# FP4 unpacking of a decoder layer: rows scaled on ScalarE, two tiles in the setup, a new order of the turns

## The chip, the cores and the metric

One Trainium2 chip, of which the program uses one core. The metric is the device time of one execution in microseconds, as the median of several runs. The engines are TensorE (PE for matmuls, PEld for its weight loads), VectorE (DVE), ScalarE (ACT), GpSimd (POOL) and SyncE (SP, which issues transfers). Each has its own instruction stream, works through it in order, and waits on semaphores for the others.

## The reference

A pre-norm decoder layer on x of 16 sequences x 128 tokens x 512 features: self-attention, cross-attention, and a feed-forward part whose weights are stored as 4-bit values.

```python
x = x + self_attention(layernorm(x), Wqkv_w, Wqkv_b)      # 16 heads of 32, rotary, causal
x = x + cross_attention(layernorm(x), ctx)                # 32 query heads on 8 key heads of 16
x = x + ffn(layernorm(x), gate_up_packed, gate_up_scales, down_packed, down_scales)

def dequant_fp4(packed, scales, group):                   # 8 values in an int32, 128 inputs share a scale
    vals = LUT[(w[:, :, None] >> shifts) & 15].reshape(out_f, in_p * 8)
    return vals * repeat(scales.T, group, axis=1)
def ffn(x, ...):                                          # hidden size I = 1408
    gate, up = split(x @ w_gu.T);  y = (silu(gate) * up) @ w_down.T
    return y / sqrt(mean(y * y) + 1e-6)
```

## The kernel before, in words

The program is three blocks, each a set of five hand-written instruction streams; a block ends when all five have ended.

**Setup.** SyncE loads constants, scales, the first packed words, the projection weights, x and ctx. TensorE transposes the scales and the weights in twelve units; for each, ScalarE writes the high fp16 part (L236) and VectorE the low part (L250).

**Attention.** A software pipeline of 19 turns, written out by `pe_turn`, `dve_turn`, `act_turn`, `pool_turn` and `sp_turn`. Turn t projects sequence t (q, k and v in that order; `project` takes a part, a PSUM bank and k-tiles), computes the self-attention of a = t - 1, normalises c = t - 2 and takes its cross-attention scores, and finishes the cross-attention of d = t - 3. Turns 0 to 3 and 15 to 18 are written out; turns 4 to 14 are one hardware loop. The order of the work in a turn is the order of these functions. Self maxima (`self_max`, L695) and cross maxima (`cross_max`, L703) are reduced by VectorE from PSUM banks; the rows of maxima go through TensorE, ScalarE and a transfer (`shift_row`, `shift_rows`) into the stacked queries. In turns 16 to 18 there is nothing to project, and `extra_z` gives three, three and two of the first eight normalised inputs of the feed-forward stage (`next_z1` and `dve_low` on VectorE, `pe_transposed`, `act_high`).

**Unpacking.** The feed-forward weights are eleven tiles of 128 hidden units, in six batches of two (the last has one), unpacked beside the attention in the turns named by `BATCH_TURNS` = 0, 1, 2, 15, 16, 17. In such a turn VectorE makes fp16 bit patterns out of the packed words in four steps (`unpack(k)`, L721 to L726: magnitude, sign, and their OR into `code`), one step each at four places of the turn, and scales the down rows (`down_rows(w)`, L735: four instructions for a tile, into `dn_rows`). TensorE transposes the codes (L446) and the rows (L438), and ScalarE copies them to `v_gu` (L917, L934) and `w_down` (L928, L936). SyncE loads the next batch's words once the last sign step has read the old ones.

**Before the turns.** VectorE normalises sequence 0 and then writes a row of ones with a memset (L1040); TensorE waits for that row and three GpSimd memsets ahead of its first transposes (L458).

**Feed-forward.** Four groups of four sequences, each over eleven tiles (L1195 and on).

## Time and profile before

| | us |
|---|---|
| median of 3 runs (lowest, highest) | 824.02 (821.91, 825.15) |
| the profiled execution | 824.46 |
| its span | 822.7 |
| setup, to the first transposes of turn 0 | 26.3 |
| turns 0, 1, 2, 3 | 18.06, 22.21, 27.82, 24.68 |
| a turn of the loop (11 of them) | about 24.66 |
| turns 15, 16, 17 | 30.85, 32.28, 29.61 |
| turn 18 and the feed-forward stage | about 339 |

Over the span TensorE is busy for 725.4 us (88%), VectorE 620.2 (75%), ScalarE 433.9 (53%) and GpSimd 317.7 (39%). The stages differ: read a stage by its own row of the table of windows, where the busy time of each engine stands beside the length, and then by the timeline of that stretch, where the brackets say how long an engine stood idle and what released it. The granted TensorE clock is 1.00 at its full level and 0.5 at the lower one; a window's figure is the mean.

### The profile page before, as it was taken

Reading aid. Unit: us, or ns where it says so; the run is one execution under the profiler, and the core shown is the slowest. Engines: PE = TensorE matmul, PEld = TensorE weight load, DVE = VectorE, ACT = ScalarE, POOL = GpSimd, SP = SyncE. Lnnn points to the kernel's source line nnn. Section 1 sums busy time; section 2 is a strip of 40 time slices with the busy share of each in tenths; the row PEclk is TensorE's granted clock in tenths of the full one; section 3 lists DMA queues with packets and bytes.
Section 4 is the critical chain, followed back from the end, with each engine's and each line's share of the span. In section 5 each row is a group of like instructions: output and inputs, shape, how many; then the busy total and the mean of one; then the engine's idle time right before and its main releaser. Section 6 shows DMA issues by size and latency. Waiting matters only on the chain. (4 is left out here: it accounts for less than half of the span.)

```text
span 822.7 us, 16810 instructions
## 1 busy us (share of the span) xinstructions
PE 725.4 (88%) x5774; PEld 413.0 (50%) x5774; DVE 620.2 (75%) x1021; ACT 433.9 (53%) x683; POOL 317.7 (39%) x345
## 2 busy tenths in 40 slices
PE   4577999999999999999877538889999899999997
PEld 3244655555555555555445213224454445455576
DVE  4798887778887778887897755999866886677641
ACT  3144756666656666656565434774445344544521
POOL 0233342444443444443341213994333433344321
PEclk9799999999999999999998658999999899999999
DMA  8600000000000000000000000000000100010011
GB/s 283 200 11 1 12 3 2 1 1 0 1 1 0 1 1 0 1 1 0 5 8 7 0 0 2 1 0 2 1 1 1 52 0 1 1 51 2 1 65 38
DMA packets 17337, 15.54 MB, mean 19 GB/s; under 512 B 10751, under 2 KB 11018, under 8 KB 17294
## 3 DMA queue, kind: packets, MB, share of 16 engines
q1 hardware_dynamic: 17294, 14.98, 5.7%
q8 instruction: 25, 0.41, 0.2%
q14 instruction: 18, 0.15, 0.1%
HBM read 10.59 MB, written 4.19 MB: 18 GB/s over the span
## 5 line engine op out<-in xcount | busy, mean ns | idle before, releaser
L1195 PE MATMUL bank<-w_high,v_gu 128*128 128x512 f16 x352 | 139.0, 395 | 17.7 <-DVE gate L1245 7.5
L1245 DVE SCALAR_TENSOR_TENSOR gate<-bank,s_gu,gate 128x512 f32<-128x512 f32 x132 | 97.8, 742 | 54.9 <-PE bank L1196 51.7
L1196 PE MATMUL bank<-w_low,v_gu 128*128 128x512 f16 x352 | 137.3, 390 | 0.0
L703 DVE TENSOR_REDUCE xneg_max<-bank 128x8 f32<-128x1024 f32 x64 | 78.3, 1223 | 13.2 <-PE bank L416 12.5
L1345 POOL TENSOR_TENSOR up_last<-up,up_last 128x512 f32<-128x512 f32 x44 | 56.4, 1281 | 79.6 <-ACT up_last L1280 70.8
L1195 PEld LDWEIGHTS bank<-w_high,v_gu 128*128 128x128 f16 x352 | 34.7, 98 | 98.8 <-issue 29.2
L860 ACT ACTIVATE xprob<-bank 128x1024 f32<-128x1024 f32 x64 | 65.6, 1025 | 33.3 <-PE bank L423 33.3
L1335 POOL TENSOR_TENSOR h<-gate,up_last 128x512 f32<-128x512 f32 x44 | 60.4, 1372 | 45.5 <-ACT gate L1285 44.7
L1280 ACT ACTIVATE up_last<-bank,s_gu 128x512 f32<-128x512 f32 x44 | 30.3, 688 | 89.3 <-PE bank L1196 89.3
L371 PE MATMUL bank<-w_high,z_high 128*128 128x512 f16 x192 | 74.1, 386 | 1.5 <-DVE z_low L744 1.5
L373 PE MATMUL bank<-w_high,z_low 128*128 128x512 f16 x192 | 73.7, 384 | 0.0
L372 PE MATMUL bank<-w_low,z_high 128*128 128x512 f16 x192 | 73.6, 383 | 0.0
L1160 PE MATMUL bank<-wd_high,h_high 128*128 128x512 f32 x132 | 72.7, 551 | 0.0
L659 POOL TENSOR_TENSOR rstd<-var,neg_half 128x1 f32<-128x1 f32 x40 | 23.5, 587 | 118.4 <-DVE var L621 118.4
L960 POOL TENSOR_TENSOR by_sin<-qk,cst 128x256 f32<-128x256 f32 x64 | 46.0, 739 | 58.9 <-DVE qk L671 58.7
L1245 DVE SCALAR_TENSOR_TENSOR up<-bank,s_gu,up 128x512 f32<-128x512 f32 x88 | 65.1, 739 | 0.4 <-PE bank L1196 0.2
L695 DVE TENSOR_REDUCE neg_max<-bank 128x4 f32<-128x512 f32 x64 | 42.4, 686 | 23.7 <-PE bank L387 23.7
L855 ACT ACTIVATE prob<-bank 128x512 f32<-128x512 f32 x64 | 36.4, 597 | 41.2 <-PE bank L395 41.2
L1280 ACT ACTIVATE gate<-bank,s_gu 128x512 f32<-128x512 f32 x44 | 30.3, 688 | 45.2 <-PE bank L1196 37.7
L1221 DVE TENSOR_TENSOR h_low<-h,h_high 128x512 fp32r<-128x512 f32 (+1 forms) x44 | 51.6, 1174 | 1.9 <-ACT h_high L1275 1.8
L1162 PE MATMUL bank<-wd_high,h_low 128*128 128x512 f32 x132 | 52.8, 400 | 0.0
L1161 PE MATMUL bank<-wd_low,h_high 128*128 128x512 f32 x132 | 52.3, 396 | 0.0
(145 smaller groups left out, 1604.9 us busy)
## 6 DMA issues: line engine op xcount, KB each, us to landing
out<-ctx_all SPq DMA_DIRECT2D x16, 256.0 KB, 2.1
x_all<-in_x SPq DMA_DIRECT2D x1, 3584.0 KB, 20.8
raw_w<-in_L_attn_Wqkv_w SPq DMA_DIRECT2D x3, 1024.0 KB, 8.7
bias<-in_L_attn_Wqkv_b SPq DMA_DIRECT2D x1, 768.0 KB, 12.5
words<-in_L_ffn_gate_up_packed SPq DMA_DIRECT2D x11, 64.0 KB, 2.2
x_all<-in_x SPq DMA_DIRECT2D x1, 512.0 KB, 11.7
xq_stack<-xmax_rows SPq DMA_DIRECT2D x32, 4.0 KB, 1.8
words<-in_L_ffn_down_packed SPq DMA_DIRECT2D x11, 32.0 KB, 2.3
```

The costliest lines, as they stand in the source:

```text
L371: nc.tensor.matmul(bank[:], z1_high[:, k, :], w_high[:, k, cols], start=(k == 0), stop=False)
L372: nc.tensor.matmul(bank[:], z1_high[:, k, :], w_low[:, k, cols], start=False, stop=False)
L373: last = nc.tensor.matmul(bank[:], z1_low[:, k, :], w_high[:, k, cols], start=False, stop=(k == KD - 1))
L703: nc.vector.tensor_reduce(xneg_max[:].rearrange("p (u h) -> p u h", u=2)[:, :, XG * j:XG * (j + 1)], x01[:].rearrange("p (u g k) -> p u g ...
L860: nc.scalar.activation(xprob[:, j::4].rearrange("p u g q -> p u (g q)"), x01[:].rearrange("p (u n) -> p u n", u=2), ACT.Exp).then_inc(a4_a ...
L1160: nc.tensor.matmul(banks[b_y + c][:], h_high[:, i, tokens], wd_high[:, i, :], start=(i == 0), stop=False)
L1195: nc.tensor.matmul(unit_bank(n, m)[:], values, z_high[:, n % 2, g, :], start=True, stop=False)
L1196: nc.tensor.matmul(unit_bank(n, m)[:], values, z_low[:, n % 2, g, :], start=False, stop=True).then_inc(t_pe.sem, 1)
L1245: nc.vector.scalar_tensor_tensor(acc[:, slot, :], unit_bank(n, m)[:], s_gu[:, w * IT:(w + 1) * IT, :][:, it, g:g + 1], acc[:, slot, :], AL ...
L1280: nc.scalar.activation(acc, unit_bank(n, m)[:], ACT.Copy, scale=s_gu[:, (m % 2) * IT:(m % 2 + 1) * IT, :][:, it, m // 2:m // 2 + 1]).then_ ...
L1335: nc.gpsimd.tensor_tensor(h[:, slot, :], gate[:, slot, :], up_last[:, slot, :], ALU.mult).then_inc(h_pool.sem, 1)
L1345: nc.gpsimd.tensor_tensor(up_last[:, slot, :], up[:, slot, :], up_last[:, slot, :], ALU.add).then_inc(t_pool.sem, 1)
```

## The change

The unpacking is rearranged, and with it the order of all turns.

- The four code steps become one function, `codes`, that a turn calls in one block (VectorE, between the second self maximum, or what stands there, and the query bias).
- The down rows are scaled by ScalarE (`down_rows`, an activation with a per-partition scale); the constant factor is folded into `s_dn` in the setup.
- The first batch is loaded on ScalarE's queue and unpacked in the setup, with buffers of its own (`rows0`, `magnitude0`, `sign0`); SyncE loads the second batch there, behind a wait for the last sign step and ahead of the loads of the other x and of ctx. The others follow in turns 0, 1, 2, 3 and 15: two tiles each, and one in turn 15. Turns 16 and 17 have none.
- The row of ones is written by ScalarE at the head of the attention block.
- The order in the turns is new on every engine: on TensorE the first key tile stands ahead of the query tiles, and the last one ahead of the values; the `extra_z` inputs come earlier; GpSimd adds the cross-attention to x ahead of the keys' low part.

Cut to its core:

```diff
@@ setup @@
+            @block.scalar
+                load_words(act, 0)
+                act.wait_ge(*w_dve.after(0, "s_dn"))
+                for w in range(2):
+                    down_rows(rows0, w, w).then_inc(w_act.sem, 1)
+                for w in range(2):
+                    act.wait_ge(*w_pe.after(0, f"gu{w}"))
+                    nc.scalar.mul(v_gu[:, w]..., banks16[2 + w], FP4_UNIT)
+                for w in range(2):
+                    act.wait_ge(*w_pe.after(0, f"down{w}"))
+                    nc.scalar.copy(w_down[:, w, :], banks[w][:])
                 for u in range(12):
...
+            @block.vector, ahead of s_gu
+                dve.wait_ge(loaded["words"], i_words(0))
+                codes(dve, 0, magnitude0, sign0, w_dve)
...
+            @block.sync
-                load_words(sp, 0)
...
                 sp.dma_start(bias[:], ...)
+                sp.wait_ge(*w_dve.after(0, "sign3"))
+                load_words(sp, 1)
                 sp.dma_start(x_all[:, X_FIRST:, :], ...)
                 sp.dma_start(ctx_all[:], ...)
@@ helpers @@
+        def down_rows(rows, w, tile):
+            for n in range(KD):
+                last = nc.scalar.activation(rows[:, w, n, :].rearrange("p (l k) -> p k l", k=4),
+                                            code[:, w, 2 * KD + n].bitcast(F16), ACT.Copy, scale=s_dn[:, tile, n:n + 1])
+            return last
-        BATCH_TURNS = (0, 1, 2, NB - 1, NB, NB + 1)
+        BATCH_TURNS = (-1, 0, 1, 2, 3, NB - 1)
@@ before the turns @@
-                nc.vector.memset(k_stack[3 * HD:3 * HD + 1, :, :], 1.0).then_inc(pads_zeroed, 1)
+                nc.scalar.activation(k_stack[3 * HD:3 * HD + 1, :, :], bc(ident[3 * HD:3 * HD + 1, :], 1, NH),
+                                     ACT.Copy, bias=1.0, scale=0.0).then_inc(pads_zeroed, 1)
@@ pe_turn, the new order (waits left out) @@
+            cross_scores_t(0); project(1, q1, (0,)); [extra z 0]; self_scores(0); self_scores(1); cross_scores_t(1)
+            project(0, q0, (0,)); project(0, q0, (1,)); self_scores(2); cross_scores_t(2)
+            project(0, q0, (2,)); project(0, q0, (3,), "q"); cross_scores_t(3)
             cross_queries(0); self_scores(3); cross_queries(1)
+            [extra z 1]; cross_sums(); project(1, q1, (1,)); [transpose of the self maxima]; project(1, q1, (2,))
+            [transposes of xo_t]; cross_keys(); [extra z 2]; down_transposes(0); project(1, q1, (3,), "k")
+            project(2, q0, (0,)); gate_up_transposes(0); self_scores_t(0); down_transposes(1)
+            cross_scores(0); self_scores_t(1); project(2, q0, (1,)); self_scores_t(2); cross_scores(1)
+            self_scores_t(3); project(2, q0, (2,)); gate_up_transposes(1); cross_scores(2)
             [sums and denominators of the self-attention]; cross_scores(3)
+            project(2, q0, (3,), "v"); [transposes of den_t and o_t]
@@ dve_turn @@
-            unpack(0) ... unpack(3), down_rows(0), down_rows(1) at six places
+            next_z1(zs[0]) at the head of the turn
             self_max(0)
+            dve_low(zs[0])
             self_max(1)
+            codes(dve, batch(t), magnitude, sign, u_dve)
             add_bias(0, "q", q0)
+            next_z1(zs[1])
             self_max(2); self_max(3)
             copy to xq_stack; cosines(0, "q")
+            dve_low(zs[1]); next_z1(zs[2])
             dve_stats(t + 1)
+            rotated("q")
             inv2, att2
+            add_bias(1, "k", q1); cross_max(0)
             dve_scale(t + 1)
             cross_max(1); cosines(1, "k")
+            dve_low(zs[2])
             cross_max(2); rotated("k"); cross_max(3); inv1, att1; v
@@ act_turn @@
             xmax_rows, z_high
-            xk16 copies
             k_copy(0); cross_exp(0)
+            act_high(zs[0])
             k_copy(1); cross_exp(1); xq16 copy; cross_exp(2)
+            xk16 copies
             cross_exp(3)
+            act_high(zs[1])
             xq_stack copy
+            down_rows(dn_rows, 0, ...) behind code3
             xo_t, max_rows
+            down_rows(dn_rows, 1, ...)
             xk_stack
+            act_high(zs[2]); w_down of tile 0
             q16; self_exp(0); self_exp(1)
+            v_gu of tile 0
             self_exp(2); self_exp(3)
+            w_down, v_gu of tile 1
             o_t, den_t, k16
```

## Rows read from the trace of the kernel before

**Rows 1.** Page: span; words' loads: engine, count, KB each, us to landing
```profile
span 822.7 us, 16810 instructions
...
words<-in_L_ffn_gate_up_packed SPq DMA_DIRECT2D x11, 64.0 KB, 2.2
```
**Rows 2.** Windows by turn: from:to, length, busy time (instructions) per engine, clock, DMA
```profile
26.30:44.36 18.06, 12.91 (x64) 6.12 (x65) 14.76 (x32) 4.68 (x7) 4.83 (x6) 0.85 0.38 105
...
66.57:94.39 27.82, 21.97 (x260) 14.10 (x259) 26.70 (x49) 13.95 (x22) 10.31 (x12) 1.00 0.05 9
...
193.46:218.11 24.65, 24.32 (x268) 14.13 (x268) 19.65 (x34) 15.64 (x23) 10.45 (x14) 1.00 0.00 1
...
390.64:421.49 30.85, 27.65 (x292) 16.30 (x291) 27.46 (x50) 18.80 (x27) 10.85 (x13) 0.94 0.05 8
421.49:453.77 32.28, 22.51 (x264) 15.14 (x263) 27.51 (x57) 17.44 (x27) 8.19 (x10) 0.84 0.03 5
453.77:483.38 29.61, 14.46 (x109) 7.95 (x109) 22.72 (x46) 11.10 (x16) 8.54 (x11) 0.64 0.00 0
```
**Rows 3.** Timeline, VectorE, turn 0: start, duration, line, operation, operands, count [idle, releaser]
```profile
28.73 0.35 DVE L721 TENSOR_SCALAR magnitude<-words 128x768 uint16<-128x768 uint16 x1
...
29.98 0.36 DVE L721 TENSOR_SCALAR magnitude<-words 128x768 uint16<-128x768 uint16 x1
...
38.31 0.93 DVE L735 TENSOR_SCALAR dn_rows<-code,s_dn 128x128 f32<-128x128 f16 x4
```
**Rows 4.** Timeline, head of turn 15: VectorE, GpSimd and TensorE
```profile
391.99 1.16 DVE L721 TENSOR_SCALAR magnitude<-words 128x768 uint16<-128x768 uint16 x1
393.07 1.41 DVE L722 TENSOR_SCALAR sign<-words 128x768 uint16<-128x768 uint16 x1
...
392.89 1.38 POOL L1000 TENSOR_TENSOR x_all<-x_all,att 128x512 f32 x1
...
395.93 0.62 PE L379 MATMUL bank<-cst,k 128*96 128x128 f16 x8 [3.07 <-DVE z_low L744]
```
**Rows 5.** Timeline, loop turn 193.46 to 218.11: TensorE, VectorE and GpSimd
```profile
210.16 0.40 PE L416 MATMUL bank<-xk_stack,xq_stack 64*128 64x128 f16 x8
...
212.13 0.40 PE L416 MATMUL bank<-xk_stack,xq_stack 64*128 64x128 f16 x8
...
216.75 1.23 DVE L703 TENSOR_REDUCE xneg_max<-bank 128x8 f32<-128x1024 f32 x1 [0.39 <-PE bank L416]
...
200.80 1.16 POOL L979 TENSOR_TENSOR xq<-z,xq 128x512 f16<-128x512 f32 x1 [2.79 <-ACT xq L891]
```
**Rows 6.** Timeline, ScalarE: casts, copies from PSUM, and a copy with a scale
```profile
194.87 0.50 ACT L877 CAST xk<-ctx_all 128x128 f16 x2
...
36.62 1.02 ACT L917 ACTIVATE v_gu<-bank 128x1024 f16<-128x1024 f16 x1 [8.53 <-PE bank L446]
...
39.99 0.58 ACT L928 COPY w_down<-bank 128x512 f32<-128x512 f32 x1 [1.41 <-PE bank L438]
...
503.66 0.69 ACT L1280 ACTIVATE up<-bank,s_gu 128x512 f32<-128x512 f32 x1
```
**Rows 7.** Timeline, end of the setup and head of turn 0: VectorE and TensorE
```profile
14.87 5.68 DVE L250 SCALAR_TENSOR_TENSOR w_low<-bank,w_high 128x512 f16<-128x512 f32 x9 [0.16 <-ACT w_high L236]
...
24.47 1.76 DVE L1040 MEMSET k_stack<- 1x2048 f16 x1 [0.48 <-issue]
...
26.30 1.12 PE L458 MATMUL bank<-cst,z 128*128 128x128 f32 x4 [7.43 <-DVE k_stack L1040]
```
**Rows 8.** Timeline, VectorE, turn 16: one z, from its statistics to its end
```profile
449.95 0.68 DVE L616 BATCH_NORM_STATS2 st<-x_all 128x6 f32<-128x512 f32 x1
...
451.85 0.73 DVE L628 TENSOR_SCALAR z<-x_all,mv,rstd 128x512 f32<-128x512 f32 x1 [0.74 <-POOL rstd L659]
```
**Rows 9.** Timeline, TensorE, end of turn 17
```profile
482.34 1.08 PE L643 MATMUL bank<-cst,z 128*128 128x128 f32 x4 [2.88 <-DVE z L628]
```
**Rows 10.** Timeline, TensorE, turn 15: transposes of one tile's codes
```profile
410.37 0.61 PE L446 MATMUL bank<-cst,code 128*128 128x128 f16 x8
```

More of the change, by code:

```diff
@@ L97, with __init__ @@
     AHEAD = 3
-    def __init__(self, sem, names, ahead=AHEAD, unit=1):
+    def __init__(self, sem, names, ahead=AHEAD, unit=1, first=0):
         self.sem = sem
@@ L103, in __init__ @@
         self.unit = unit
+        self.first = first
         assert len(set(self.names)) == len(self.names)
@@ L109, in after @@
     def after(self, b, name):
-        count = (b + self.ahead) * len(self.names) + self.names.index(name) + 1
+        count = (b - self.first + self.ahead) * len(self.names) + self.names.index(name) + 1
         return self.sem, count * self.unit
@@ L219, in _ @@
                 last.then_inc(w_pe.sem, 1)
+                pe.wait_ge(*w_dve.after(0, "code3"))
+                for w in range(2):
+                    for n in range(2 * KD):
+                        last = nc.tensor.transpose(banks16[2 + w][:, n * P:(n + 1) * P],
+                                                   code[:, w, n].rearrange("p k l -> p (k l)").bitcast(F16), ident16)
+                    last.then_inc(w_pe.sem, 1)
+                pe.wait_ge(*w_dve.after(0, "s_dn"))
+                for w in range(2):
+                    pe.wait_ge(*w_act.after(0, f"rows{w}"))
+                    for n in range(KD):
+                        last = nc.tensor.transpose(banks[w][:, n * P:(n + 1) * P], rows0[:, w, n, :], ident)
+                    last.then_inc(w_pe.sem, 1)
                 for u in range(12):
@@ L507, in pe_turn @@
                 cross_scores_t(3)
-            if zs[0] is not None:
-                pe.wait_ge(*a1_dve.after(NB - 1, "bv"))
-                pe.wait_ge(*l_dve.after(zs[0] - 1, "low"))
-                pe_transposed(pe, zs[0], z1, q0)
             if exists(c):
@@ L522, in pe_turn @@
                 cross_queries(1, t0_16)
+            if zs[1] is not None:
+                pe.wait_ge(*l_dve.after(zs[1] - 1, "low"))
+                pe_transposed(pe, zs[1], z1, q0)
             if exists(d):
@@ L754, in dve_turn @@
                 q_copy(1, t1_16)
-            if batch(t) is not None:
-                unpack(1)
             if exists(c):
@@ L774, in dve_turn @@
                 self_max(3)
-            if batch(t) is not None:
-                unpack(3)
             if exists(c):
@@ L871, in act_turn @@
                 nc.scalar.copy(z1_high[:].rearrange("p k q -> p (k q)"), t0[:]).then_inc(a1_act.sem, 1)
-            if exists(c):
-                if isinstance(c, int) and c == 0:
-                    act.wait_ge(loaded["ctx"], 16)
-                act.wait_ge(*a3_pe.after(c - 1, "ks"))
-                for s in (0, 1):
-                    last = nc.scalar.copy(xk16[:, :, s, :].rearrange("p (j u) d -> p j u d", u=2),
-                                          ctx_all[:, c, :].rearrange("p (u j d) -> p j u d", u=2, d=XD))
-                last.then_inc(a3_act.sem, 1)
             if exists(a):
@@ L893, in act_turn @@
                 cross_exp(2)
+            if exists(c):
+                if isinstance(c, int) and c == 0:
+                    act.wait_ge(loaded["ctx"], 16)
+                act.wait_ge(*a3_pe.after(c - 1, "ks"))
+                for s in (0, 1):
+                    last = nc.scalar.copy(xk16[:, :, s, :].rearrange("p (j u) d -> p j u d", u=2),
+                                          ctx_all[:, c, :].rearrange("p (u j d) -> p j u d", u=2, d=XD))
+                last.then_inc(a3_act.sem, 1)
+            if exists(d):
                 cross_exp(3)
-            if zs[0] is not None:
-                act_high(act, zs[0], q0)
+            if zs[1] is not None:
+                act_high(act, zs[1], q0)
             if exists(c):
```

304 lines of the change are left out of this document (158 added, 146 removed).

## The prediction

> **What bounds the kernel now.** Three views, in this order. First the head of the page and the table of busy windows, cut at the starts of the turns [rows 1, 2]; the profiled execution took 824.46 us, of which 822.7 is the span. The reader is to see three kinds of stage. A loop turn is bound by TensorE: 24.32 of 24.65 us busy. Turn 2 is bound by VectorE: 26.70 of 27.82. Turns 15, 16 and 17 are bound by neither: 30.85, 32.28 and 29.61 us with TensorE at 27.65, 22.51 and 14.46, and with a granted clock below 1, while turn 17 has no projection and no self-attention left. The last two fifths of the span are the feed-forward stage, whose code the change leaves alone. Second, the timeline of VectorE next to GpSimd, to see why the late turns are long: the first two unpack instructions of turn 15 take 1.16 and 1.41 us where the same form takes 0.35 [rows 3, 4]. GpSimd is adding to x at that time. They sit ahead of z_low, so TensorE waits 3.07 us for it and runs at the lower level of its clock for a while (mean 0.94 over the turn) [rows 2, 4]. Third, the order inside a loop turn, to see what the new order can cost: the first cross-score group starts 16.70 us into the turn (210.16 less 193.46), the second 1.97 behind it, and the last cross maximum ends at 24.52 (217.98) [rows 2, 5]. Four such maxima, each waiting for its own group, end the turn almost together with TensorE's own list.
>
> **Setup, and the row of ones.** Today the memset of one partition, 1.76 us on VectorE, holds the first transposes: z is there at 23.99 (24.47 less 0.48 idle), and they start at 26.30 [rows 7]. On ScalarE the 2048 elements take at most 2.0 us (a 1024-element copy takes 1.02 [rows 6]) and lie beside VectorE's first normalisation; they are off the path if ScalarE enters the block with the others. Gain 2.25. Against that stands the unpacking of two tiles, which nothing covers. Its words land at about 6 us (an estimate, 5 to 7: four loads issued in the first 4 us, 2.2 to landing [rows 1], beside the big weight loads). The codes take four times 1.25 = 5.0 [rows 3], to 11.0; scales, 11.4. Then ScalarE does eight rows. Nearest rows: two 128-element casts in 0.50 us, so 0.25 each; a scale from a column adds up to 0.11 (0.69 with it, 0.58 without, for 512 elements); I take 0.33, 2.6 in all (2.0 to 2.9) [rows 6]. Then two copies of 1024 (2.0) and two of 512 (1.1): 17.1 [rows 6]. Only then come the twelve weight units, 0.6 on ScalarE for the first and then 0.63 each on VectorE (5.68 for nine) [rows 7]: 7.6, so VectorE ends at about 25.3 instead of 20.55 (14.87 + 5.68), 4.7 later. SyncE's wait for "sign3" also pushes the loads of x and ctx behind it by some 4 us; they are awaited only in turns 1 and 2, tens of microseconds later, but SyncE's own end of the block moves too, to about the same time as VectorE's. Net of the 2.25: turn 0 starts **2.4 later** (0 to 5).
>
> The Trainium skill, "ScalarE: Activation LUTs", Rules for kernel authors, speaks against the move of the rows: multiplications belong on VectorE, which is faster per element. Here four rows took VectorE 0.93 us undisturbed [rows 3] and would take ScalarE 1.17 by that page's instruction cost, an estimate of 4 x 0.293; the sum above has 1.3, and by the page it would be 0.3 shorter.
>
> **Turns 0 to 3.** VectorE loses the eight row instructions of each turn, about 2 x 0.93 undisturbed [rows 3], ScalarE gains 2.6 and has room (13.95 of 27.82 busy in turn 2) [rows 2]. But the four code steps are no longer spread: they stand in one block of 5.0 us between the second and third self maxima, and queued behind it are the query bias, the last two maxima and, through them, TensorE's transpose of the maxima and all behind that. In turn 0 nothing waits for the maxima, and VectorE, 14.76 of 18.06 busy [rows 2], sets its end today: without the rows (1.9 undisturbed, at most twice that, where GpSimd runs) the turn gets 1.9 to 4 shorter, 3.6 taken, as the key bias also waits less for the second tile's rows. In turn 1 TensorE reaches the transpose some 4 us before the maxima, whose 5.0 of codes stand ahead of them; the rows that no longer hold its end give back 1.9 to 2.8, and the turn gets 1.5 longer (1 to 2). Together **2.1 gained**. In turn 2, with few cross-attention groups to fill the wait, the turn still goes from VectorE's 26.7 to about 26.3: **1.7 gained** (from 28.0, with the step between turns). Turn 3 is new to unpacking: four groups of transposes at about 0.45 each (0.61 busy, of which the next covers the tail) add 1.8 to TensorE [rows 10], and one code step meets GpSimd's low part of the cross queries (1.16) [rows 5]; with 0.8 for that, **2.8 lost**.
>
> That last 0.8 rests on a stall of today: the sign step began while GpSimd's addition (392.89, 1.38) ran and ended 0.2 after it [rows 4].
>
> **The loop, eleven turns without unpacking.** The new order moves work but adds none, so TensorE's list keeps its length. Between the first and second cross-score group it has today one key tile and two groups of transposed self scores, 1.97 in all with a cross group of 0.4, so I count 0.65 for a tile and 0.45 for a self group (estimates). Now that key tile and the first self group stand before the first cross group, and a value tile that was there stands behind it: the group starts about 0.4 later; and VectorE now has the next turn's normalisation between the first and second maxima instead of before the first. Walked through with the durations of before, the third group waits 0.2 to 0.5 for the second maximum, where today it waits for nothing, and the rest of the list is as before. I take 0.3 a turn, **3.3 lost**; bounds -0.4 (all of today's waits gone, TensorE has only 0.33 idle in a turn) and +0.8.
>
> **Turn 15** has one tile, whose codes come in the middle. The 3.07 wait goes with the half clock behind it, and one tile's transposes (0.9). It becomes a loop turn with 0.95 on top, 25.75: **5.1 gained**. What is late next is the same cross maximum as in the loop.
>
> **Turns 16 and 17** lose all unpacking: 22.51 of TensorE and 27.51 of VectorE in 32.28 us, 22.72 of VectorE in 29.61 [rows 2]. In their place the normalisations of the feed-forward input come earlier, one at the start of the turn. From its statistics to its end a z takes 2.6 us of VectorE with the wait for GpSimd (449.95 to 452.58) [rows 8], so the copy of the query stack is no earlier than today; what is gained is behind it, where the second and third z no longer stand before the maxima. In turn 17 the last z holds TensorE for 2.88 [rows 9], and that goes. In both turns the end is then the first cross-score group's start and four maxima behind it, today 7.8 from start to end [rows 5]: the group starts some 17.7 and 18.8 into the turns, and they end at 25.3 and 26.0 (estimates, with each z at 2.6 and the rest as today; 2 either way): **7.0** and **3.6 gained**. **Turn 18** keeps that chain; 0.3 gained, as one normalisation less is pending at its start. The feed-forward stage starts from the same state: nothing.
>
> **Sum.** +2.4 - 2.1 - 1.7 + 2.8 + 3.3 - 5.1 - 7.0 - 3.6 - 0.3 = -11.3. From the profiled execution, 824.46, that gives 813.2; it stood 0.44 over the median of 824.02, so I forecast **812.7** for the median.
>
> **Rivals.** (a) The new order costs the loop nothing and gives back its waits: -0.4 instead of +0.3 in eleven turns, 812.7 - 7.7 = 805. For it: TensorE is 24.32 of 24.65. Against it: the first cross-score group moves back and the maxima behind it have no slack [rows 5]. (b) Turns 16 and 17 are chains already: the normalisation at the head replaces the unpacking at the head, and only half of 10.6 is gained; 812.7 + 5.3 = 818, or 821 where turn 0 also starts 5 later instead of 2.4. For it: the clock in turn 17 was 0.64, with TensorE waiting for others throughout [rows 2]. Against it: the 2.88 wait for z [rows 9]. This is also the case in which the change does little of what it says. (c) **Slower**: in the loop the first cross-score group and the normalisation both go onto the chain of maxima. Today the last maximum ends 7.82 after the group's start (217.98 less 210.16). If the group starts 0.9 later and the normalisation's 0.8 is not hidden, the turn grows by 1.5, 16.5 in eleven, against 14.6 gained elsewhere: 812.7 - 3.3 + 16.5 = 825.9, with the setup's upper bound 828. It decides from 1.33 a turn on (14.6 / 11). For it: GpSimd's products run at that time and can hold the normalisation as they held the sign step [rows 4]. Against it: the interval between the groups (about 2 us) is longer than a maximum.
>
> (d) The normalisation between the first two maxima always waits until GpSimd's running product ends, as the sign step did [rows 4], and the third group waits 0.5 behind it in each turn: 812.7 + 11 x 0.2 = 814.9. The Trainium skill, "SBUF — State Buffer", Who interferes with whom, has this as a rule: GpSimd and VectorE's two-port modes exclude one another for whole instructions, whoever comes first. By that rule the time is (d)'s; the trace agrees in turn 15, 1.41 against 0.35 us.
>
> **How the numbers follow.** Forecast 0.48, (a) 0.16, (b) 0.14, (c) 0.07, (d) 0.15. The range leaves out (c) and the end of (a): 803.5 to 821. The measurement tells about 0.5%, 4.1 us, from no change, so faster means below 819.9: the forecast, (a), (d) and a third of (b), 0.83; same, the rest of (b), 0.10; slower 0.07.
>
> **What would show it.** Cut by turns, the changed profile should have: turn 0's first transpose near 28.7; turn 3 near 27.5; loop turns of 24.8 to 25.1 whose wait is the third cross-score group's for a maximum; turn 15 without a half-clock stretch; turns 16 and 17 near 25 to 26. Wrong would be a loop turn above 25.5 or at 24.3, a setup that ends where it does now, or late turns that stay near 30 because z holds them.

## The result

The changed kernel takes 820.73 us (median of 11 runs, 818.45 to 823.17) beside 823.78 for the kernel before (11 runs, 821.91 to 826.05): a ratio of 0.9964, 95% interval 0.9950 to 0.9979. That is 3.05 us or 0.36%, inside the 0.5% that was called no change. The forecast was 812.7.

The head of its page, to stand beside [rows 1]: span, then the share of each engine.

```profile
span 818.9 us, 16806 instructions
...
PE 724.5 (88%) x5774; PEld 418.1 (51%) x5774; DVE 595.5 (73%) x976; ACT 454.4 (55%) x728; POOL 326.0 (40%) x345
```

VectorE lost 24.7 us of work (620.2 to 595.5) and ScalarE took over 20.5. The span fell by 3.8 only, so nearly all of that came off a path that did not set the time, or was given back. Where, the windows show, cut at the first transposes of each turn's z: turns 0, 1, 2, 3, a loop turn, turn 15, and 16, 17 (these from the transposes of the cross maxima, as in [rows 2]). Columns as there.

```profile
31.80:46.81 15.01, 12.70 (x64) 6.45 (x65) 10.38 (x22) 6.48 (x14) 4.89 (x6) 0.78 0.09 16
46.81:74.23 27.42, 21.70 (x208) 13.80 (x206) 17.80 (x33) 14.67 (x26) 7.55 (x8) 0.88 0.05 9
74.23:102.77 28.54, 24.05 (x260) 15.31 (x260) 23.55 (x42) 16.52 (x30) 10.01 (x12) 0.88 0.05 8
102.77:130.71 27.94, 26.01 (x293) 16.12 (x292) 25.35 (x46) 21.39 (x35) 11.28 (x14) 1.00 0.03 6
...
204.78:229.41 24.63, 24.14 (x267) 14.45 (x268) 19.33 (x34) 16.09 (x23) 11.24 (x14) 1.00 0.00 1
402.05:427.38 25.33, 24.88 (x280) 15.11 (x279) 21.33 (x41) 18.43 (x29) 9.72 (x13) 1.00 0.01 2
427.38:454.11 26.73, 19.45 (x239) 13.08 (x239) 20.20 (x38) 14.93 (x23) 7.44 (x10) 0.94 0.01 2
454.11:480.21 26.10, 12.94 (x98) 6.87 (x98) 16.02 (x31) 9.70 (x14) 6.42 (x9) 0.71 0.01 1
```

Turns 1 and 2 of the kernel before, cut in the same way, and TensorE's waits in its turn 1 for the keys and for the transpose of the maxima:

```profile
44.36:66.57 22.21, 19.01 (x207) 12.30 (x208) 19.10 (x40) 11.60 (x17) 5.83 (x7) 1.00 0.07 11
66.57:94.64 28.07, 22.22 (x260) 14.22 (x260) 26.81 (x50) 13.95 (x22) 10.56 (x12) 1.00 0.05 9
...
46.74 0.62 PE L379 MATMUL bank<-cst,k 128*96 128x128 f16 x8 [0.85 <-POOL k L956]
...
54.42 0.28 PE L530 MATMUL bank<-cst,neg_max 128*16 128x128 f32 x1 [1.04 <-DVE neg_max L695]
```

By stage, in us:

| stage | before | after | difference | predicted |
|---|---|---|---|---|
| setup, to the first transposes of turn 0 | 26.30 | 31.80 | +5.50 | +2.4 |
| turn 0 | 18.06 | 15.01 | -3.05 | -3.6 |
| turn 1 | 22.21 | 27.42 | +5.21 | +1.5 |
| turn 2 | 28.07 | 28.54 | +0.47 | -1.7 |
| turn 3 | 24.66 | 27.94 | +3.28 | +2.8 |
| eleven loop turns | 271.59 | 271.34 | -0.25 | +3.3 |
| turn 15 | 30.60 | 25.33 | -5.27 | -5.1 |
| turn 16 | 32.28 | 26.73 | -5.55 | -7.0 |
| turn 17 | 29.61 | 26.10 | -3.51 | -3.6 |
| turn 18 | 18.94 | 18.55 | -0.39 | -0.3 |

The late turns gained most of what was foreseen (14.3 of 15.7 us in turns 15 to 17). The setup and turns 1 and 2 took it back, by 9.0 us more than foreseen. Two places of the timeline show how. The setup, VectorE, ScalarE and TensorE:

```profile
9.87 0.36 DVE L210 TENSOR_SCALAR magnitude<-words 128x768 uint16<-128x768 uint16 x1 [8.76 <-DMA words<-in_L_ffn_down_packed]
...
14.94 0.23 DVE L306 TENSOR_SCALAR s_dn<-bank 128x48 f32<-128x48 f16 x1
...
15.21 2.57 ACT L219 ACTIVATE rows<-code,s_dn 128x128 f32<-128x128 f16 x8 [11.10 <-DVE s_dn L306]
17.58 1.95 ACT L288 ACTIVATE v_gu<-bank 128x1024 f16<-128x1024 f16 x2
...
31.80 1.09 PE L522 MATMUL bank<-cst,z 128*128 128x128 f32 x4 [5.22 <-DVE z L694]
```

The first code step starts at 9.87 because it waits for the words; from there on every length is near the predicted one: 5.0 us of codes (to 14.86), 2.57 for eight rows, 1.95 for two copies. Turn 1 and turn 2, VectorE and TensorE:

```profile
55.56 0.35 DVE L210 TENSOR_SCALAR magnitude<-words 128x768 uint16<-128x768 uint16 x1
...
61.06 1.28 DVE L761 TENSOR_REDUCE neg_max<-bank 128x4 f32<-128x512 f32 x2
...
50.94 1.06 PE L443 MATMUL bank<-cst,k 128*96 128x128 f16 x16 [2.63 <-POOL k L998]
...
62.40 0.38 PE L598 MATMUL bank<-cst,neg_max 128*16 128x128 f32 x1 [3.07 <-DVE neg_max L761]
...
88.20 0.38 PE L598 MATMUL bank<-cst,neg_max 128*16 128x128 f32 x1 [4.14 <-DVE neg_max L761]
88.37 0.63 PE L435 MATMUL bank<-w_high,z_high 128*128 128x512 f16 x1
...
92.99 0.38 PE L437 MATMUL bank<-w_high,z_low 128*128 128x512 f16 x1
```

The code block holds VectorE from 55.56 to 60.5, the last two self maxima come behind it, and TensorE waits 3.07 us for them in turn 1 and 4.14 in turn 2. Behind that wait the same 512-column matmul takes 0.63 instead of 0.38 until 92.99: the lower level of the clock (1.2 GHz). In the kernel before, with one code step at a time, the wait for the maxima in turn 1 was 1.04 us and the clock of the turn 1.00.

### The profile page after: what moved, and what is told of

Read it like the earlier page. It is cut to its first block and busy times, and to the rows that moved or that the text cites. A ratio compares the mean times of both kernels' runs of the same rounds, so it can differ in the third digit from the quotient of the medians.

```text
span 818.9 us, 16806 instructions
## 1 busy us (share of the span) xinstructions
PE 724.5 (88%) x5774; PEld 418.1 (51%) x5774; DVE 595.5 (73%) x976; ACT 454.4 (55%) x728; POOL 326.0 (40%) x345
## 5 line engine op out<-in xcount | busy, mean ns | idle before, releaser
L435 PE MATMUL bank<-w_high,z_high 128*128 128x512 f16 x192 | 76.0, 396 | 1.5 <-DVE z_low L782 1.5
L1002 POOL TENSOR_TENSOR by_sin<-qk,cst 128x256 f32<-128x256 f32 x64 | 50.0, 802 | 45.6 <-DVE qk L737 45.6
L725 POOL TENSOR_TENSOR rstd<-var,neg_half 128x1 f32<-128x1 f32 x40 | 28.8, 720 | 74.6 <-DVE var L687 74.6
L1239 PEld LDWEIGHTS bank<-w_low,v_gu 128*128 128x128 f16 x352 | 35.6, 101 | 23.5 <-issue 2.6
```

Of the source, the lines that this page charges most:

```text
L435: nc.tensor.matmul(bank[:], z1_high[:, k, :], w_high[:, k, cols], start=(k == 0), stop=False)
L1239: nc.tensor.matmul(unit_bank(n, m)[:], values, z_low[:, n % 2, g, :], start=False, stop=True).then_inc(t_pe.sem, 1)
```

## The experiments

Stages below are cut as in the table. Ratios are to the kernel before in the same series, with their 95% interval. That kernel's median was 823.78 us in the series of the result and 824.61, 825.00 and 823.23 in those of the experiments, so medians of different series compare to about 1 to 2 us only.

**The words ahead of the weights.** Undoes one part: who loads the first words, and when.

```
+            load_words(sp, 0)
             for part, name in enumerate(("wq", "wk", "wv")):
                 sp.dma_start(raw_w ...)
...
-            load_words(act, 0)
```

> The changed kernel, with the four transfers of the first two tiles' packed words issued by SyncE ahead of the three weight loads instead of by ScalarE beside them. Theory A (the words, issued at 0.7 to 2.8 us, land only at 9.87 us because the weights' 3 MB share the same 16 DMA engines with them): the first codes instruction starts at 6.5 to 7.5 us instead of 9.87, the first transposes of turn 0 come 2 to 3 us earlier than 31.80, and the whole is 2 to 3 us (0.3%) shorter than the changed kernel. Rival B (the words are slow by their own small pieces, or are held by something ahead of the weights): they land within 0.7 us of 9.87 and the time is that of the changed kernel. Rival C (TensorE's twelve weight units, which wait for the weights, now start later, because the weights are behind the words): words early, but turn 0 not earlier.

Measured: 816.82 us, ratio 0.990 (0.987 to 0.993). VectorE and TensorE in the setup, then turn 1:

```profile
6.29 0.36 DVE L210 TENSOR_SCALAR magnitude<-words 128x768 uint16<-128x768 uint16 x1 [5.17 <-DMA words<-in_L_ffn_down_packed]
...
28.23 1.08 PE L522 MATMUL bank<-cst,z 128*128 128x128 f32 x4 [5.23 <-DVE z L694]
...
42.74:71.72 28.98, 22.98 (x208) 14.56 (x206) 17.54 (x33) 14.67 (x26) 7.56 (x8) 0.82 0.05 8
```

Theory A: although they are issued 1.7 us later than by ScalarE, the words are there at 6.29 instead of 9.87, and turn 0 starts 3.57 earlier. B and C fall. Turn 1 took back 1.56 in this execution: its waits are about those of the changed kernel (2.64 and 3.35), its clock is lower, 0.82 instead of 0.88. By the medians the whole is 3.9 below the changed kernel, by the ratios 5.3, by the start of the feed-forward stage in the trace 1.9 (496.85 instead of 498.76).

**The block behind the fourth maximum.** Only its place in VectorE's order changes.

```
-            codes(dve, batch(t), magnitude, sign, u_dve)
             add_bias(0, "q", q0)
             next_z1(zs[1])
             self_max(2); self_max(3)
+            codes(dve, batch(t), magnitude, sign, u_dve)
```

> The changed kernel, with VectorE's block of twelve codes instructions moved from behind the second maximum of the self scores to behind the fourth. Theory A (in turns 1 and 2 the block, 5 us, stands ahead of the last two maxima, for which TensorE then waits 3.07 and 4.1 us at the transpose of the maxima): turns 1 and 2 take 24 to 25.5 us instead of 27.42 and 28.54, turn 3 about 25 instead of 27.94, and the whole is 5 to 9 us (0.6 to 1.1%) shorter. Rival B (the 5 us of VectorE come out in a later wait of the same turn, since VectorE as a whole is late): the wait at the transpose of the maxima goes, one of nearly its size appears behind it (the query bias, the rotated keys), and the whole changes by less than 2 us.

Measured: 843.27 us, ratio 1.0229 (1.0201 to 1.0258), the worst kernel of the study. TensorE in turn 0, then in turn 1:

```profile
48.17 1.12 PE L502 MATMUL bank<-cst,dn_rows 128*128 128x128 f32 x4 [6.75 <-ACT dn_rows L219]
...
65.93 0.28 PE L598 MATMUL bank<-cst,neg_max 128*16 128x128 f32 x1 [0.89 <-DVE neg_max L761]
72.69 1.09 PE L502 MATMUL bank<-cst,dn_rows 128*128 128x128 f32 x4 [5.84 <-ACT max_rows L948]
```

The wait for the maxima did fall to 0.89, as A said, but another of 5.84 took its place: the rows follow the codes, and TensorE's list has their transposes next. In turn 0 the block now also stands behind the query bias, which waits for the projection, and the turn grew from 15.01 to 22.63. Rival B had the right mechanism, and was far too small. A block of five microseconds stalls what waits for it as well as what is queued behind it.

**No unpacking in the setup.** The batches stand in turns 0 to 3, 15 and 16, and the words go by SyncE.

```
-        BATCH_TURNS = (-1, 0, 1, 2, 3, NB - 1)
+        BATCH_TURNS = (0, 1, 2, 3, NB - 1, NB)
```

> The changed kernel without the unpacking in the setup: its six batches stand in turns 0, 1, 2, 3, 15 and 16 (in turn 16 the last, single tile), in its own order of work. Theory A (the setup's unpack lies on the path from the loads to turn 0 almost whole, and a batch in turn 15 or 16 costs less than it): the first transposes of turn 0 at 24 to 24.5 us instead of 31.80, turn 15 1 us longer, turn 16 1 to 2 us longer, the whole 4 to 6 us (0.6%) shorter than the changed kernel. Rival B (a batch at the end costs in turn 16, where little covers it, what it did before, 5.5 us): setup shorter by 7.5, turns 15 and 16 longer by 7, the whole within 1 us.

Measured: 818.71 us, ratio 0.9927 (0.9898 to 0.9955). The first transposes come at 24.00, turn 15 takes 26.69 and turn 16, with one tile, 31.80 instead of 26.73. The setup's 7.8 us are back, but a single tile in turn 16 costs 5.07 and the second tile in turn 15 1.36. B's account of the turns is nearer; 2.0 us are left by the medians (820.73 less 818.71) and 3.0 by the ratios, between A's 4 to 6 and B's 1.

**The row of ones alone**, on the kernel before.

```
-                nc.vector.memset(k_stack[3 * HD:3 * HD + 1, :, :], 1.0)
+                nc.scalar.activation(k_stack[3 * HD:3 * HD + 1, :, :], bc(ident[...], 1, NH), ACT.Copy, bias=1.0, scale=0.0)
```

> The kernel before, with one edit: the row of ones is written by ScalarE ahead of its turns instead of by VectorE behind the first normalisation. Theory A (the 1.76 us memset and its handover stand on the path to the first transposes of turn 0): these at 24.0 to 24.4 us instead of 26.30, and the whole 2.0 to 2.5 us (0.27%) shorter than before. Rival B (the bias or the weights' copies release turn 0 next): 1 us or less is gained. Rival C (turn 0's later work waits for ScalarE, which starts later by the 1.9 us of the row): turn 0 longer by what the setup gained, the whole the same.

Measured: 820.94 us, ratio 0.9967 (0.9945 to 0.9988), TensorE's first transposes:

```profile
24.20 1.09 PE L458 MATMUL bank<-cst,z 128*128 128x128 f32 x4 [5.22 <-DVE z L628]
```

Theory A: 2.10 us earlier than [rows 7], and every turn behind as long as before within 0.2. By the ratios this one line is worth as much as the whole change (0.9967 and 0.9964): if the parts add, the rest of it, unpacking and order, came out at about nothing.

**The block cut in two.** Two of the four planes ahead of the first self maximum, two where the block stood, in every turn that unpacks.

```
+            codes(dve, batch(t), magnitude, sign, u_dve, (0, 1))
             self_max(0)
             dve_low(zs[0]); self_max(1)
-            codes(dve, batch(t), magnitude, sign, u_dve)
+            codes(dve, batch(t), magnitude, sign, u_dve, (2, 3))
```

> The changed kernel, with VectorE's block of twelve codes instructions cut in two: the first two planes (six instructions, 2.5 us) stand ahead of the first maximum of the self scores, where VectorE waited 1.05 and 2.14 us in turn 1, the other two where the whole block stood. Theory A (a block of 5.2 us in one piece stalls whatever stands behind it, and its time, not its place, is the loss): the wait at the transpose of the maxima falls by 2 to 2.5 us in turns 1 and 2, turn 1 takes 24.5 to 25.5 us instead of 27.42, turn 2 25.5 to 26.5 instead of 28.54, turn 3 26 to 27.5 instead of 27.94, and the whole is 4 to 7 us shorter than the changed kernel. Rival B (VectorE's sum of work sets these turns): the wait appears behind it, and the whole changes by less than 1.5 us. Rival C (the first half delays the first maxima by as much): the second pair of self scores waits for them, and the turns are as long as before the edit.

Measured: 822.33 us, ratio 0.9977 (0.9962 to 0.9992). Turns 1, 2 and 3:

```profile
48.02:71.30 23.28, 18.78 (x208) 12.17 (x206) 16.64 (x33) 14.62 (x26) 7.37 (x8) 1.00 0.06 10
71.30:99.39 28.09, 23.48 (x259) 15.40 (x260) 24.03 (x42) 15.90 (x30) 9.84 (x12) 0.94 0.05 8
99.39:130.88 31.49, 27.69 (x292) 16.45 (x292) 25.75 (x46) 21.25 (x35) 10.91 (x14) 0.95 0.03 5
```

Each theory has a turn. Turn 1 follows A, 4.14 shorter and at full clock, since VectorE stood idle ahead of the first maximum there; turn 0, whose code is the same, is 1.02 longer in this execution, so the two together are 3.12 shorter. Turn 2 hardly moves, and turn 3 grows by 3.55: with cross-attention in the turn VectorE has no idle time at that place, and the first half delays the first maxima (C). The next run shows that wait in the timeline.

**Both, the cut and the early words.** Its edits are those of the two runs above.

> The changed kernel with two edits together: the codes block cut in two as in the run above, and the words of the first two tiles issued by SyncE ahead of the weights. Theory A (the two losses are of different stages and add up): first transposes of turn 0 at 28.2 us, turns 1 to 3 4 to 6 us shorter together, the whole 6 to 9 us shorter than the changed kernel and 9 to 12 us (1.1 to 1.5%) shorter than the kernel before. Rival B (turn 1 takes back what the setup gains, as its keys come no earlier): the whole 1 us or less below the split block alone.

Measured: 818.40 us, ratio 0.9927 (0.9904 to 0.9949). The first transposes come at 28.00, turns 1 to 3 take 23.28, 28.09 and 31.50 as with the cut alone. TensorE at the third self-score group of turn 2 and of turn 3:

```profile
76.51 0.38 PE L449 MATMUL bank<-cst 128*128 128x512 f16 x1 [3.58 <-DVE neg_max L761]
...
104.89 0.59 PE L449 MATMUL bank<-cst 128*128 128x512 f16 x1 [2.99 <-DVE neg_max L761]
```

In the changed kernel that wait is 0.19 us in turn 2. The two edits add up about as A said, but the cut on its own brings nothing, so the expected 9 to 12 us below the kernel before were 6 to 6.6.

**The batches of turns 2 and 3 back in turns 16 and 17**, all else as changed.

```
-        BATCH_TURNS = (-1, 0, 1, 2, 3, NB - 1)
+        BATCH_TURNS = (-1, 0, 1, NB - 1, NB, NB + 1)
```

> The changed kernel, with the batches of turns 2 and 3 put into turns 16 and 17, as in the kernel before; the order of work, the setup and the rows on ScalarE are the changed kernel's. Theory A (the gain of turns 16 and 17 comes from the batches that left them, the loss of turns 2 and 3 from those that came): turn 2 25 us or less instead of 28.54, turn 3 24.6 instead of 27.94, turn 16 31 to 32.3 instead of 26.73, turn 17 29 to 29.6 instead of 26.10. Rival B (turns 2, 16 and 17 owe their times to the new order): turns 16 and 17 stay below 28 us with a batch in them, and turn 2 stays above 27 without one.

Measured: 823.41 us, ratio 0.9977 (0.9961 to 0.9993). Turns 2, 3 and 16:

```profile
74.40:95.59 21.19, 20.00 (x236) 12.52 (x236) 17.93 (x30) 10.96 (x18) 10.15 (x12) 1.00 0.01 2
95.59:120.22 24.63, 24.10 (x268) 14.41 (x268) 19.40 (x34) 16.03 (x23) 11.14 (x14) 1.00 0.01 2
...
418.24:454.10 35.86, 24.97 (x263) 16.73 (x264) 25.70 (x50) 20.21 (x35) 7.52 (x10) 0.81 0.03 5
```

Theory A. This run prices a batch of the new form by turn: 7.35 in turn 2 (28.54 less 21.19; 6.3 and 6.7 from its 27.52 and 27.93 with the early words and without the setup's batch), 3.3 in turn 3, 3.35 in turn 17 (29.45, one tile), 9.1 in turn 16 (35.86 less 26.73). In turn 16 the new order with the whole block is 3.6 worse than the old one with single steps. Theory A had put that turn at 32.3 at most.

**The rows back on VectorE**, in the turns.

```
             self_max(2); self_max(3)
+            rows of tile 0: nc.vector.tensor_scalar(dn_rows[:, 0, n, :] ..., code ..., s_dn ..., None, ALU.mult)
...
             cosines(0, "q")
+            rows of tile 1
@@ act_turn @@
-            down_rows(dn_rows, 0, ...)
-            down_rows(dn_rows, 1, ...)
```

> The changed kernel, with the scaling of the down rows of turns 0 to 3 and 15 put back on VectorE, behind the fourth maximum of the self scores (first tile) and behind the query's cosines (second tile); the setup's rows stay on ScalarE. Theory A (VectorE is what runs late in turns 1 to 3, and the rows, 0.93 us undisturbed for each tile, come on top there): each of turns 0 to 3 1 to 2 us longer, the whole 4 to 8 us longer than the changed kernel. Rival B (the waits of turns 1 to 3 are for the place of the block alone, and VectorE has room behind it): the whole within 1.5 us of the changed kernel, so that the move to ScalarE has brought nothing here. Rival C (ScalarE, from which 11 us of rows are taken, sets turns 0 to 3): the whole 2 us or more shorter.

Measured: 824.15 us, ratio 0.9991 (0.9973 to 1.0010). Turn 0 takes 17.17, turn 1 28.06, turn 2 29.38 and turn 3 27.98: longer by 2.16, 0.64, 0.84 and 0.04, together 3.7; the whole is 3.4 longer by the medians and 2.2 by the ratios. So the move to ScalarE does bring something, in turn 0 above all, though less than A's 4 to 8 and, outside turn 0, below A's 1 to 2 a turn.

**Places by price.** The early words, and no batch in turn 2; the last tile goes into turn 17.

```
-        BATCH_TURNS = (-1, 0, 1, 2, 3, NB - 1)
+        BATCH_TURNS = (-1, 0, 1, 3, NB - 1, NB + 1)
```

> The changed kernel with the words of the first two tiles ahead of the weights, and with the batches in the setup and in turns 0, 1, 3, 15 and 17: turn 2 has none, two tiles stand in turn 15 and the last one in turn 17. Prices of a batch from the runs before: 7.35 us in turn 2 (28.54 with it, 21.19 without), 3.3 in turn 3, 3.35 in turn 17, some 1 for a second tile in turn 15. Theory A (the price of a batch belongs to its turn): turn 2 at 21 to 21.5, turn 17 at 28 to 29.5, turn 15 at 26.3 to 26.7, the whole 2 to 4 us shorter than with the words alone ahead, near 813 to 815. Rival B (what leaves turn 2 is taken back in turn 3, whose keys and maxima come no earlier): turn 3 is 3 us or more longer, and the whole is no shorter.

Measured: 815.12 us, ratio 0.9896 (0.9877 to 0.9914). Turn 2 takes 21.37, turn 3 27.58, turn 15 27.35 and turn 17 29.09. The lengths of the turns are A's (turn 15 0.65 above its range), and turn 3 takes nothing back. A gain of the whole is not shown: it is 1.7 below the early words alone by the medians, where A gave 2 to 4, and 0.3 by the ratios, whose intervals overlap. In the traces the feed-forward stage starts 3.6 earlier (493.24 instead of 496.85), but not through the batches that moved: turn 2 is 6.15 shorter than with the early words alone, turns 15 and 17 are 2.03 and 4.37 longer. The 3.6 come from turns whose code is the same in both, turn 1 above all (26.64 instead of 28.98, at a clock of 0.94 instead of 0.82).

**The places, and the cut in turn 1 alone.**

```
+            if t in (1,): codes(dve, batch(t), magnitude, sign, u_dve, (0, 1))
             self_max(0)
             dve_low(zs[0]); self_max(1)
-            codes(dve, batch(t), magnitude, sign, u_dve)
+            codes(dve, batch(t), magnitude, sign, u_dve, (2, 3) if t in (1,) else range(4))
```

> The kernel of the places (setup, 0, 1, 3, 15, 17, words ahead of the weights), with VectorE's codes block cut in two in turn 1 alone, half of it ahead of the first self maximum. Theory A (in turn 1 VectorE idles 2 us ahead of that maximum, so half of the block fits there, the wait at the transpose of the maxima falls from 3.35 to about 1.7 us, and TensorE's clock stays whole): turn 1 at 23.3 to 24 us, turn 0 as without the cut, the whole 4 to 5.5 us shorter than with the places alone, near 809 to 811. Rival B (the keys' wait of 2.6 us at the head of turn 1 lowers the clock by itself): turn 1 above 26.

Measured: **811.38 us, ratio 0.9848 (0.9827 to 0.9869)**, the best of the study: 12 us below the kernel before and some 9 below the changed one. The page's span and turns 1 and 2:

```profile
span 806.7 us, 16806 instructions
...
42.51:66.22 23.71, 20.17 (x208) 13.21 (x206) 16.79 (x33) 14.61 (x26) 7.38 (x8) 0.93 0.06 10
66.22:87.59 21.37, 20.00 (x235) 12.50 (x236) 18.40 (x30) 10.95 (x18) 10.04 (x12) 1.00 0.01 2
```

Theory A has the wait and the turn: turn 1 is 2.9 shorter than with the places alone, the wait for the maxima is down to 0.89, and no stretch at the lower clock follows it. The whole is 3.7 shorter by the medians of one series, just under what A gave, and the intervals are apart. But the clock did not stay whole: behind the keys' wait of 2.64 TensorE ran at 1.2 GHz from 47.97 to 50.51, which makes the turn's 0.93. So rival B's mechanism is there, without its turn above 26.

**Half a block.** The code steps of planes 2 and 3 work on 32 columns of one row group in turns 1, 2, 3 and 15; the kernel leaves out the rest of those codes.

```
+                small = k > 1 and i > 1
-                nc.vector.tensor_scalar(magnitude[:, 0:n], half_words, ...)
+                nc.vector.tensor_scalar(part(magnitude[:, 0:n]), part(half_words), ...)
```

> The changed kernel, in whose batches of turns 1, 2, 3 and 15 the last two of the four planes of codes are made on one row group of 32 columns instead of on all (so those tiles hold wrong codes; the instructions, their order and their waits stay). It takes about 1.5 to 2 us of VectorE's work out of each of these turns. Theory A (a batch costs twice: by TensorE's wait for the maxima behind the block, and by the clock that TensorE loses with it): the wait at the transpose of the maxima in turn 2 falls from 4.14 to 2 to 2.6 us, the granted clock of turns 1 and 2 goes from 0.88 to 0.94 or more, and each of the two turns is 2.5 to 4.5 us shorter, more than the work taken out. Rival B (VectorE's work counts one for one): each is shorter by what was taken out, 1.5 to 2 us, at the same clock. Rival C (another chain sets these turns): less than 1 us each.

Measured: 815.72 us, ratio 0.9903 (0.9881 to 0.9924). Turns 1 and 2, and TensorE's wait in each:

```profile
47.63:71.08 23.45, 18.67 (x207) 12.25 (x206) 15.32 (x33) 14.61 (x26) 7.37 (x8) 1.00 0.06 10
71.08:97.48 26.40, 23.42 (x259) 15.13 (x260) 22.03 (x42) 16.40 (x30) 10.01 (x12) 0.94 0.05 9
...
60.78 0.28 PE L601 MATMUL bank<-cst,neg_max 128*16 128x128 f32 x1 [1.99 <-DVE neg_max L764]
...
83.53 0.28 PE L601 MATMUL bank<-cst,neg_max 128*16 128x128 f32 x1 [2.62 <-DVE neg_max L764]
```

Turn 1 lost 2.48 us of VectorE's work and 3.97 of its length, turn 2 1.52 and 2.14. Both give more than was taken out, as in theory A, with turn 2 a little below its range; the clock goes from 0.88 to 1.00 and to 0.94. In turn 2 the excess of 0.6 is TensorE's busy time (24.05 to 23.42). In turn 1 the busy time fell by 3.03 (21.70 to 18.67), and not all of that is the edit's: a stretch at the lower clock is missing behind the keys' wait too, which stands ahead of the block and is 2.63 in both kernels, and turn 0, whose code is the same, is 0.76 longer (15.77).

**The second half of the block behind the fourth maximum**, in turns 2 and 3, with the cut of turn 1 and the early words.

```
             self_max(1)
-            codes(dve, batch(t), magnitude, sign, u_dve)
+            codes(dve, batch(t), magnitude, sign, u_dve, (0, 1) if t in (2, 3) else ...)
             add_bias(0, "q", q0)
             self_max(2); self_max(3)
+            if t in (2, 3): codes(dve, batch(t), magnitude, sign, u_dve, (2, 3))
```

> The changed kernel with the words of the first two tiles ahead of the weights; the codes block is cut in two in turn 1 (half ahead of the first self maximum) and, in turns 2 and 3, with its second half behind the fourth self maximum. Theory A (the wait behind the block falls with its length, and the rows that wait for the second half come late by less than that): turn 1 at 23.3 to 24, the waits at the transpose of the maxima in turn 2 at 1.5 to 2 us instead of 4.14, turn 2 at 25 to 26.5, turn 3 at 27 to 28, the whole 6 to 8 us shorter than with the words alone ahead, near 809 to 811. Rival B (the stall moves to the rows' transposes, as when the whole block stood there): turn 2 at 28 or more, and the whole only the 4 to 5.5 us of turn 1 shorter.

Measured: 817.30 us, ratio 0.9920 (0.9902 to 0.9937). TensorE in turn 2, and the turn:

```profile
78.88 0.28 PE L598 MATMUL bank<-cst,neg_max 128*16 128x128 f32 x1 [1.63 <-DVE neg_max L761]
82.44 0.59 PE L471 MATMUL bank<-cst,xk 128*128 128x128 f16 x4 [2.63 <-DVE xq_stack L828]
...
67.42:96.85 29.43, 24.46 (x260) 15.53 (x260) 23.91 (x42) 16.09 (x30) 10.13 (x12) 0.88 0.05 8
```

A falls: the wait for the maxima is 1.63, as it said, but one of 2.63 for the query stack appears behind it, and the turn is longer. B has the turn, with another victim than the one it named, but not the whole, which is no shorter than with the early words alone (817.30 and 816.82). For turns 2 and 3 together no place of the whole block or of its halves was better than the changed kernel's own (56.48 us; 59.58 with the cut, 59.30 here, 63.02 behind the fourth maximum). With turn 2 empty they are shorter, but its batch is then paid for in other turns.

## Why the prediction missed, step by step

**Setup, net +2.4 (0 to 5): measured +5.50.** The step that failed is the landing of the words, put at "about 6 us (an estimate, 5 to 7)". They landed at 9.87, 3.9 late; the terms behind it came out 0.8 shorter together. The estimate took its time to landing from a median over eleven loads, most of which run alone later on [rows 1], and gave no price to what the change does with these: it takes them from SyncE's queue, where they stood ahead of the weights, to ScalarE's, beside them. Put back ahead of the weights they do land by 6.29, and turn 0 starts at 28.23, where "near 28.7" was forecast. The Trainium skill has the rule that was needed ("DMA: Bandwidth & Descriptors", Issuing engines are not separate DMA queues): transfers of different engines run on the same 16 DMA engines and interleave, and a second issuer saves only the time to issue. The runs agree: issued at 0.7 to 2.8 us by ScalarE, the words landed 3.6 us later than issued at 2.4 to 4.4 by SyncE in front. The other terms of the setup held: the codes 5.0 (5.0), eight rows 2.57 (2.6), the copies 3.0 (3.1), the row of ones 2.10 alone (2.25).

**Turn 0, -3.6: measured -3.05.** Right in its reason: with the rows back on VectorE it is 2.16 longer.

**Turn 1, +1.5: measured +5.21.** The step that failed is "TensorE reaches the transpose some 4 us before the maxima, whose 5.0 of codes stand ahead of them; the rows ... give back 1.9 to 2.8". It priced one wait, and left out another at the head of the turn and what follows a wait; and the rows gave back less. TensorE's idle time grew by 2.52 (3.20 to 5.72): 2.03 more at the maxima (3.07 instead of 1.04) and 1.78 more at the first keys (2.63 instead of 0.85), less 1.3 of small waits that went, of which the rows' is 0.74. The keys are turn 0's gain handed back: they come from the end of turn 0's chain (k on GpSimd), 19.14 after its start instead of 20.44, 1.3 earlier, while the turn ends 3.05 earlier. TensorE's busy time grew by 2.69 (19.01 to 21.70) for the same matmuls (207 and 208 records): that is the clock, 1.00 before and 0.88 after. It fell twice, and about half of the 2.69 stands behind the keys' wait and not behind the block:

```profile
52.15 0.63 PE L436 MATMUL bank<-w_low,z_high 128*128 128x512 f16 x1
...
55.47 0.38 PE L437 MATMUL bank<-w_high,z_low 128*128 128x512 f16 x1
...
62.57 0.63 PE L435 MATMUL bank<-w_high,z_high 128*128 128x512 f16 x1
...
65.80 0.38 PE L435 MATMUL bank<-w_high,z_high 128*128 128x512 f16 x1
```

Without the clock's part turn 1 would stand 2.5 longer.

**Turn 2, -1.7: measured +0.47.** The step was "the turn still goes from VectorE's 26.7 to about 26.3". VectorE's work fell by 3.26 (26.81 to 23.55), more than counted, and TensorE's idle time by 1.36 (5.85 to 4.49); but TensorE's busy time rose by 1.83 for the same 260 matmuls, all of it the clock at 0.88 behind the wait of 4.14. A busy share near one was read as the bound that the turn would keep; once the same work stood in one piece, the bound was what is queued behind it. A turn 2 without unpacking takes 21.19 in the new order.

**Turn 3, +2.8: measured +3.28**, 3.3 by the run that takes its batch away. Right in both terms: TensorE is busy for 1.73 more (1.8 counted), and one code step beside GpSimd's low part took 1.20 where the others take 0.35 (0.8 counted).

**Loop, +3.3 (-4.4 to +8.8): measured -0.25.** Here the forecast was too dark by 3.55, about halfway to rival (a): the new order costs the loop nothing, but gives back no waits either. The mechanism was there, at its small end: the third cross-score group does wait for the second maximum, by 0.22, but the turn is no longer for it, as TensorE's busy time is 0.18 less (24.32 to 24.14). VectorE and TensorE in the loop turn:

```profile
223.29 0.54 DVE L694 TENSOR_SCALAR z<-x_all,mv,rstd 128x512 f32 x1
...
225.17 1.02 DVE L743 TENSOR_TENSOR rot<-qk,cst 128x512 f32<-128x512 f32 x1
...
225.40 0.40 PE L480 MATMUL bank<-xk_stack,xq_stack 64*128 64x128 f16 x8 [0.22 <-DVE xneg_max L769]
```

Rival (d) and the rule behind it named the normalisation as what GpSimd's product would hold. It took 0.54 us while such a product ran (222.72 to 224.42), so it was not held. In the same turn the rotation by cosines, beside GpSimd's addition to x, took 1.02 where 0.70 is its time earlier in the turn; TensorE waits for nothing behind it in that turn. The Trainium skill ("SBUF — State Buffer", Who interferes with whom) has a VectorE instruction with two SBUF inputs contend with a GpSimd instruction that reads SBUF. The trace is compatible with that, 1.02 against 0.70 us.

**Turn 15, -5.1: measured -5.27. Turn 17, -3.6: measured -3.51. Turn 16, -7.0: measured -5.55.** Right in their mechanism: in turn 15 the wait of 3.07 is gone and the clock is 1.00, and for turns 16 and 17 the run with the late places shows it by putting the batches back, 35.86 and 29.45. Turn 16 missed by a clock of 0.94: in the run with the second half behind the fourth maximum, at 1.00, the same code took 25.24, where 25.3 was forecast.

**The sum.** Against -11.3 stand about -3.8 in the trace. Of the 7.5 between them the setup is 3.1, by the words' landing, and the lower clock 4.5 (2.69 and 1.83 in turns 1 and 2, some 3 of it behind the block, an estimate from the stretches above); the loop's 3.55 in the other direction is about undone by turn 16's 1.45, the rest of turn 1, turn 0's 0.55 and turn 3's 0.5. Rival (b) gave 818 to 821 and so the right time, in part by luck: its half gain in turns 16 and 17 did not happen, 9.06 of 10.6 came. Its later setup did, 5.50.

## What to carry to other kernels

Work that is spread in small steps through an in-order queue should be priced as steps when it is gathered: one block of 5 us costs whoever is queued behind it, or whoever waits for it, and TensorE often paid for a long wait again, in part, by the clock behind it. A stage has a price per unit of moved work, and it differed here from 3.3 to 9.1 us between neighbouring turns, so measure a turn with and without it before choosing the places. When a load is moved to another engine's queue, look at what it now runs beside, since its time to landing elsewhere says nothing about that.

## What was not expected of the hardware

The lower clock behind waits of a few microseconds costs about half as much as the waits: in turns 1 and 2 of the changed kernel 4.5 us of slower matmuls beside 9.8 of waits (2.63, 3.07 and 4.14). In turns 1 to 3 of every kernel looked at, TensorE's waits for the self maxima between 2.62 and 4.14 us were followed, at once or within 2.1 us, by a stretch at 1.2 GHz of 2.1 to 6.1 us; those of 0.89, 1.70 and 1.99 by none. The length of the wait alone does not tell: the wait of 2.63 or 2.64 us for the keys of turn 1, the same in eleven kernels, was followed by such a stretch in six (in the changed kernel from 51.84 to 55.14) and by none in five.

Stages whose code is untouched are not constant either: turn 0 took 14.4 to 16.0 us with a clock of 0.82 to 0.73, and turns 16 to 18 together 71.0 to 72.9. Turn 0 and the keys' wait go together: in the ten of the eleven kernels with the same turn 0, it took 15.5 to 16.0 us in the five without a stretch behind the keys, and 14.4 to 15.2 in the five with one. So a gain in turn 1 is better read from turns 0 and 1 together. What decides between these was not tried.
